# Cross-attention over 6272 keys: four PSUM banks for projections, one transposing DMA per head, a negated running minimum

## The chip, the cores and the metric

The kernel runs on one core of a Trainium2 chip. The metric is the device time of one execution, in microseconds (us); lower is better. The engines are named as in the profile: PE is TensorE (PEld its weight loads), DVE is VectorE, ACT is ScalarE, POOL is GpSimd, SP is SyncE, which here issues every DMA.

## The reference

One layer with 64 query tokens of width 512 and a context of 6272 tokens of width 512, all fp32:

```
q = LN(x) @ wq        (32 heads of 128, rotary positions, scale 1/sqrt(128))
k = ctx @ wk, v = ctx @ wv     (8 heads of 128; k with rotary positions)
scores = q k^T + mask;  attn = softmax(scores);  y = x + (attn v) @ wo
y2 = y + gelu(LN(y) @ ((w1, w2 product) * sparse_mask) + b2)
out = four-stream mixing of LN(y2): RMS-normed logits, 50 Sinkhorn iterations
      of a 4x4 matrix for each token, a 128x128 branch, a gate
```

Four query heads share one key/value head, so each key/value head sees 4 x 64 = 256 query rows, that is two query tiles of 128 rows.

## The kernel before, in words

**Blocks, units and slots.** The context is walked in 7 blocks (`b`) of 896 keys (7 tiles of 128). Within a block there are 4 units (`g`), each with two key/value heads, and a unit has two slots: `s = 0` and `s = 1`, one for each head. Head number over the whole run is `h = 8b + 2g + s`, 56 in all. The softmax is online: for each head a running maximum `m_run` and sum `l_run` are kept for both query tiles, and the output `acc` is scaled by a factor `fac` each time.

**Split arithmetic.** A product of fp32 matrices is made as three matmuls of a high and a low part (`split_matmul`, L457 to L461). So each operand is first split: the high part by a copy on ACT, the low part by a subtraction on DVE or POOL.

**The projections of a unit** come in four pieces for the keys (one head by half a block, 12 matmuls of 448 columns) and four for the values (two key tiles, 24 matmuls of 256 columns; the last piece has one tile, 12). In slot `s = 0` PE projects the values of its own unit, in slot `s = 1` the keys of the next unit, with `fill(i)`, i = 0 to 3. A key piece is multiplied by cosines and sines on DVE (`k_rope`, L1030 to L1032), added on POOL (L884), copied to `kt_hi` on ACT (L719) and subtracted to `kt_lo` on POOL (L889). A value piece is copied to `v_hi` on ACT (L712) and subtracted to `v_lo` on DVE (L1040). All pieces go through two PSUM banks, `p_kv[i % 2]`, so that piece i waits until piece i - 2 has been read.

**The softmax of a head**, for query tile i = 0, 1: PE makes the scores in two PSUM banks for each tile (`p_s`, four banks in all). DVE adds the mask and takes the maximum in one instruction (L1064), with a copy of the old maximum ahead of it and a difference and a negation behind it (L1063, L1070, L1071). ACT takes the exponential of the difference (`fac`, L736) and of the scores (L738), and writes them, lifted by 32768, as an fp16 high plane (L745); DVE writes the fp16 low plane (L1047). SP sends both planes of a tile through a transposing DMA into `turned` (L356), one DMA for each tile. ACT turns the result into `pt_hi` and `pt_lo` (L728), first four key tiles, then three, in the same slot; PE multiplies it with the values into `p_o` in the next slot (`pe_pv`).

**Order.** There is no scheduler: each engine runs its own list, written out slot by slot in `pe_slot`, `act_slot`, `dve_slot` and the SP block, and semaphores join them. POOL runs `rotate(...)` for pieces 0 to 3. The first block (`b = 0`) also projects the queries and splits the weights. The last slot multiplies w1 with w2 (`pe_mix`) where others project keys. In `s = 0` the list of ACT ends with pt part 0, `v_hi` 2, pt part 1, `v_hi` 3. The middle five blocks are a hardware loop (`Fori`) on PE, ACT, DVE and POOL. After the last block come the output projection and the rest of the layer, some 120 us of mostly small steps.

Of the kernel before, what the change touches and what calls it, by code (L numbers as in the profile page):

```python
# [14 lines left out]
F16 = mybir.dt.float16  # L15
ALU = mybir.AluOpType
# [3 lines left out]
P = 128  # L20
# [69 lines left out]
def perceiver(nc, A):  # L90
    with ExitStack() as ctx:
# [43 lines left out]
        turned = place("turned", [P, 2, KT, 2, P], F16, R_TURNED)  # L135
# [40 lines left out]
        m_run = sb("m_run", [P, 16])  # L176
        m_old = sb("m_old", [P, 16])
        m_neg = sb("m_neg", [P, 16])
        m_drop = sb("m_drop", [P, 16])
# [46 lines left out]
        p_s = ps("p_s", [P, 2, 2, 512])  # L226
        p_kv = [ps(f"p_kv{i}", [P, 512]) for i in range(2)]
# [34 lines left out]
        max_negated = sem("max_negated")  # L262
        max_dropped = sem("max_dropped")
        max_kept = sem("max_kept")
# [5 lines left out]
        probs_turned = [sem(f"probs_turned{i}") for i in range(2)]  # L270
# [50 lines left out]
        def _(sp):  # L321
# [65 lines left out]
            for h in range(HKV):  # L387
# [8 lines left out]
                for i in range(2):  # L396
                    turn_probs(h, i)
# [11 lines left out]
            def sp_block(b):  # L409

                for h in range(HKV):
                    if h == HKV - 1:
                        load_mask(b + 1)
                    for i in range(2):
                        turn_probs(HKV * b + h, i)
# [17 lines left out]
            for h in range(HKV * (NB - 1), HKV * NB):  # L433
# [9 lines left out]
                for i in range(2):  # L443
                    turn_probs(h, i)
# [18 lines left out]
        def pe_project_k(pe, b, g, i):  # L463
# [14 lines left out]
            for c in range(DC):  # L478
                w = slice(head * DH, (head + 1) * DH)
                last = split_matmul(p_kv[i % 2][:, 0:HB], wk_hi[:, c, w], wk_lo[:, c, w],  # L480
# [3 lines left out]
        def pe_project_v(pe, b, g, i):  # L484

            u = UNITS * b + g
            if i >= 2:
                need(pe, v_lo_ready, 4 * u + i - 1)
            else:
                need(pe, k_products, 4 * u + i + 3)  # L490
            if i == 0 and isinstance(b, int) and b == 0:
                pe.wait_ge(w_lo_ready, 2 * g + 2)
            for j, t in enumerate(v_tiles(i)):
                for c in range(DC):
                    k = slice(t * P, (t + 1) * P)
                    w = slice(g * 2 * DH, (g + 1) * 2 * DH)
                    last = split_matmul(p_kv[i % 2][:, j * 2 * DH:(j + 1) * 2 * DH], ct_hi[:, c, k], ct_lo[:, c, k],
# [16 lines left out]
        def pe_scores(pe, b, g, s, i):  # L514
# [7 lines left out]
            need(pe, scores_masked, 2 * h + i - 1)  # L522
# [13 lines left out]
        def pe_pv(pe, h, s, p, v_count):  # L536
# [3 lines left out]
            if p == 0:  # L540
                need(pe, acc_added, h)
# [848 lines left out]
```

## Time and profile before

| what | value |
|---|---|
| median of 3 runs | 1146.02 us (1139.64 to 1148.05) |
| the profiled execution: its own time | 1142.72 us |
| its span, first to last instruction | 1140.9 us |
| PE busy | 980.1 us, 86% |
| DVE busy | 781.4 us, 68% |
| ACT busy | 587.9 us, 52% |
| POOL busy | 346.2 us, 30% |
| mean granted TensorE clock | 0.93 of full |

Busy time is time in which at least one instruction of the engine runs. A matmul's record overlaps the next one's, so the distance between starts tells what one costs, and busy PE is not PE at its peak. The table says which engine has the most work, and not which wait ends last in a stage; the rows further down are for that.

### The profile page before, as it was taken

To read this page: it belongs to the slowest core of one execution; us is meant where nothing else is said; L and a number is where in the kernel's file an instruction comes from. 1 tells how busy PE (TensorE), PEld (TensorE's weight loads), DVE (VectorE), ACT (ScalarE), POOL (GpSimd) and SP (SyncE) were. 2 spreads that over 40 slices of the span, in tenths; PEclk is the share of its full clock that TensorE was granted. 3 is DMA by queue.
4 is the path that set the end of the run, shared out by engine and by line. 5 is a ranking of instruction groups with operands and counts; after the bars stand their busy time and mean duration, and the time that the engine had idled before them with its cause. 6 is when DMAs were issued, how large, how long until landed. Compare 5 with 4: busy or idle time off the path is not lost.

```text
span 1140.9 us, 18256 instructions
## 1 busy us (share of the span) xinstructions
PE 980.1 (86%) x6152; PEld 900.4 (79%) x6152; DVE 781.4 (68%) x1785; ACT 587.9 (52%) x971; POOL 346.2 (30%) x268
## 2 busy tenths in 40 slices
PE   5999998999989999999989999899998999799200
PEld 5989997888978888988889888889888889756100
DVE  5766768667767677677676677776678667441777
ACT  3545665655656557556556565656666556430100
POOL 3354343232233231333222333222333322300200
PEclk9989999999999999899989999899998999899655
DMA  9343673343242433442252432443244342760000
GB/s 285 74 105 100 160 171 68 84 93 65 66 99 59 83 64 80 84 97 58 52 113 57 95 74 48 97 99 69 58 97 119 59 65 55 228 194 1 0 0 5
DMA packets 253147, 99.18 MB, mean 87 GB/s; under 512 B 206833, under 2 KB 244593, under 8 KB 253105
## 3 DMA queue, kind: packets, MB, share of 16 engines
q1 hardware_dynamic: 253104, 98.64, 38.3%
q8 instruction: 23, 0.38, 0.1%
q14 instruction: 20, 0.16, 0.0%
HBM read 47.11 MB, written 0.13 MB: 41 GB/s over the span
## 4 chain that ended last, share of the span: by engine, by line
DVE 32%; PE 20%; issue 15%; ACT 14%; DMA 11%; POOL 5%; SPq 1%; DVEq 1%; ACTq 0%; POOLq 0%
DMA turned<-planes 9%; DVE planes L1047 9%; DVE rs L1032 4%; DVE rc L1030 4%; DVE rs L1031 4%; PE p_kv L459 3%; ACT pt_lo L728 3%; PE p_kv L461 3%; PE p_kv L460 3%; ACT scores L738 3%; PE p_kv L655 2%; ACT planes L745 2%; ACT pt_hi L728 2%; POOL rc L884 2%; DVE l_run L1079 2%
## 5 line engine op out<-in xcount | busy, mean ns | idle before, releaser
L884 POOL TENSOR_TENSOR rc<-rc,rs 128x448 f32<-128x448 f32 x112 | 174.9, 1561 | 536.1 <-DVE rs L1032 536.1
L459 PE MATMUL p_kv<-ct_hi,wk_hi 128*128 128x448 f32 x448 | 180.0, 402 | 60.8 <-DVE rs L1032 55.2
L459 PE MATMUL p_kv<-wv_hi,ct_hi 128*128 128x256 f32 x784 | 222.7, 284 | 1.4 <-DVE v_lo L1040 1.4
L460 PE MATMUL p_kv<-wv_lo,ct_hi 128*128 128x256 f32 x784 | 222.3, 284 | 0.0
L461 PE MATMUL p_kv<-wv_hi,ct_lo 128*128 128x256 f32 x784 | 222.1, 283 | 0.0
L1040 DVE TENSOR_TENSOR v_lo<-p_kv,v_hi 128x512 fp32r<-128x512 f32 x112 | 70.0, 625 | 163.3 <-ACT v_hi L712 163.3
L719 ACT ACTIVATE kt_hi<-rc 128x448 fp32r<-128x448 f32 x112 | 64.7, 578 | 218.2 <-POOL rc L884 218.2
L461 PE MATMUL p_kv<-ct_hi,wk_lo 128*128 128x448 f32 x448 | 175.5, 392 | 0.0
L460 PE MATMUL p_kv<-ct_lo,wk_hi 128*128 128x448 f32 x448 | 174.8, 390 | 0.0
L1047 DVE SCALAR_TENSOR_TENSOR planes<-scores,planes 128x896 f16<-128x896 f32 x112 | 145.2, 1301 | 28.3 <-ACT planes L745 26.7
L459 PEld LDWEIGHTS p_kv<-ct_hi,wk_hi 128*128 128x128 f32 x448 | 91.4, 204 | 84.6 <-DVE rs L1032 72.9
L889 POOL TENSOR_TENSOR kt_lo<-rc,kt_hi 128x448 fp32r<-128x448 f32 x112 | 130.3, 1164 | 89.7 <-ACT kt_hi L719 89.7
L459 PEld LDWEIGHTS p_kv<-wv_hi,ct_hi 128*128 128x128 f32 x784 | 151.0, 193 | 1.8 <-DVE v_lo L1040 1.8
L460 PEld LDWEIGHTS p_kv<-wv_lo,ct_hi 128*128 128x128 f32 x784 | 151.0, 193 | 0.0
L461 PEld LDWEIGHTS p_kv<-wv_hi,ct_lo 128*128 128x128 f32 x784 | 150.9, 193 | 0.0
L728 ACT ACTIVATE pt_hi<-turned 128x1024 fp32r<-128x1024 f16 x112 | 105.4, 941 | 62.0 <-DMA turned<-planes 56.0
L1064 DVE CUSTOM_DVE_ANT_0 scores<-p_s,mask_sb,m_run 128x896 f32<-128x896 f32 x112 | 128.4, 1146 | 0.0
L459 PE MATMUL p_o<-pt_hi,v_hi 128*128 128x256 f32 x392 | 112.6, 287 | 5.1 <-issue 5.1
L738 ACT ACTIVATE scores<-scores,m_neg 128x896 f32<-128x896 f32 x112 | 115.3, 1030 | 0.0
L461 PE MATMUL p_o<-pt_hi,v_lo 128*128 128x256 f32 x392 | 111.8, 285 | 0.0
L460 PE MATMUL p_o<-pt_lo,v_hi 128*128 128x256 f32 x392 | 111.8, 285 | 0.0
L745 ACT ACTIVATE planes<-scores 128x896 f16<-128x896 f32 x112 | 106.5, 951 | 5.2
(146 smaller groups left out, 1767.2 us busy)
## 6 DMA issues: line engine op xcount, KB each, us to landing
ctx_raw<-in_ctxT SPq DMA_DIRECT2D x49, 256.0 KB, 3.9
stage<-in_wq SPq DMA_DIRECT2D x16, 512.0 KB, 6.7
cos_sb<-in_cosT SPq DMA_DIRECT2D x7, 448.0 KB, 4.4
sin_sb<-in_sinT SPq DMA_DIRECT2D x7, 448.0 KB, 4.5
mask_sb<-in_mask SPq DMA_DIRECT2D x14, 224.0 KB, 3.6
wo_ct<-in_wo SPq DMA_DIRECT2D x1, 2304.0 KB, 14.7
stage<-in_wk SPq DMA_DIRECT2D x4, 512.0 KB, 4.8
stage<-in_wv SPq DMA_DIRECT2D x4, 512.0 KB, 4.5
```

The source lines that it names most:

```text
L459: nc.tensor.matmul(out, w_hi, x_hi, start=start, stop=False)
L460: nc.tensor.matmul(out, w_hi, x_lo, start=False, stop=False)
L461: return nc.tensor.matmul(out, w_lo, x_hi, start=False, stop=stop)
L719: nc.scalar.activation(kt_hi[:, i // 2, f * HB:(f + 1) * HB], rc[:, i % 2, 0:HB], ACT.Copy).then_inc(k_hi_ready, 1)
L728: nc.scalar.activation(dst[:, tiles, :].rearrange("p t n -> p (t n)"), turned[:, plane, tiles, :, :].rearrange("p t i q -> p (t i q)"), AC ...
L738: nc.scalar.activation(scores[:, i, :], scores[:, i, :], ACT.Exp, bias=m_neg[:, col:col + 1], accum_out=rsum[:, col:col + 1]).then_inc(pro ...
L745: nc.scalar.activation(planes[:, i, 0, :], scores[:, i, :], ACT.Copy, scale=LIFT).then_inc(plane_hi_ready, 1)
L884: nc.gpsimd.tensor_tensor(rc[:, i % 2, 0:HB], rc[:, i % 2, 0:HB], rs[:, i % 2, 0:HB], ALU.add).then_inc(k_rotated, 1)
L889: nc.gpsimd.tensor_tensor(kt_lo[:, i // 2, f], rc[:, i % 2, 0:HB], kt_hi[:, i // 2, f].bitcast(F32), ALU.subtract).then_inc(k_lo_ready, 1)
L1040: nc.vector.tensor_tensor(v_lo[:, tiles, :].rearrange("p t n -> p (t n)"), p_kv[i % 2][:, 0:n * 2 * DH], v_hi[:, tiles, :].bitcast(F32).re ...
L1047: nc.vector.scalar_tensor_tensor(out=planes[:, i, 1, :], in0=scores[:, i, :], scalar=LIFT, in1=planes[:, i, 0, :], op0=ALU.mult, op1=ALU.s ...
L1064: nc.vector.tensor_tensor_reduce(out=scores[:, i, :].rearrange("p (f n) -> p f n", f=2), in0=p_s[:, i, :, 0:HB], in1=mask_sb[:, :].rearran ...
```

## The change

1. **PSUM.** `p_s` shrinks from four banks to two, which both query tiles use in turn; `p_kv` grows from two banks to four, one for each piece. A key piece waits for the value piece with its number to be read, and the other way round. Scores of tile 1 now wait for the masking of tile 0.
2. **Running minimum.** The masking instruction computes the negated score and the minimum of the negated scores, reading the old value from one half of `n_run` and writing the new one to the other, by the parity of the block. The copy, the difference and the negation go; the exponentials take scale -1 and the value as bias. For that the block number must be known when the program is built, so the loops of ACT and DVE are written out five times. PE and POOL keep theirs. The two small instructions on `l_run` become two fused ones.
3. **Transposition.** One DMA for each head turns the planes of both tiles: twice the bytes in one instruction. It waits for both tiles' low planes.
4. **The pt conversion** is cut by query tile in place of key tiles (four instructions of 896 elements), and moves to the head of ACT's list in the next slot, ahead of that slot's exponentials. `pe_pv` part 0 waits for all four.
5. **Order.** PE: scores 0, fill 0, scores 1, (in `s = 1`: fill 1), pv part 0, the next fill, pv part 1, the rest. DVE and ACT follow it as the diff shows.

```
-        p_s = ps("p_s", [P, 2, 2, 512])
-        p_kv = [ps(f"p_kv{i}", [P, 512]) for i in range(2)]
+        p_s = ps("p_s", [P, 2, 512])
+        p_kv = [ps(f"p_kv{i}", [P, 512]) for i in range(4)]
...
-            def turn_probs(h, i):
-                sp.wait_ge(planes_ready, 2 * h + i + 1)
+            def turn_probs(h):
+                sp.wait_ge(planes_ready, 2 * h + 2)
                 need(sp, pt_hi_ready, 2 * h)
                 need(sp, pt_lo_ready, 2 * h)
-                sp.dma_start_transpose(turned[:, :, :, i, :].rearrange("p a t q -> p (a t) q"),
-                                       planes[:, i, :, :].rearrange("p a k -> p (a k)")).then_inc(probs_turned[i], 16)
+                sp.dma_start_transpose(turned[:, :, :, :, :].rearrange("p i a t q -> p (i a t) q"),
+                                       planes[:, :, :, :].rearrange("p i a k -> p (i a k)")).then_inc(probs_turned, 16)
...
         def pe_project_k(pe, b, g, i):
-            if i >= 2:
-                need(pe, k_products, 4 * u + i - 1)
-            else:
-                need(pe, v_lo_ready, 4 * (u - 1) + i + 3)
+            need(pe, v_lo_ready, 4 * (u - 1) + i + 1)
...
         def pe_project_v(pe, b, g, i):
-            if i >= 2:
-                need(pe, v_lo_ready, 4 * u + i - 1)
-            else:
-                need(pe, k_products, 4 * u + i + 3)
+            pe.wait_ge(k_products, 4 * u + i + 1)
...
         def pe_scores(pe, b, g, s, i):
-            need(pe, scores_masked, 2 * h + i - 1)
+            need(pe, scores_masked, 2 * h + i)
...
         def pe_pv(pe, h, s, p, v_count):
-            pe.wait_ge(pt_hi_ready, 2 * h + p + 1)
-            pe.wait_ge(pt_lo_ready, 2 * h + p + 1)
             if p == 0:
+                pe.wait_ge(pt_hi_ready, 2 * h + 2)
+                pe.wait_ge(pt_lo_ready, 2 * h + 2)
                 need(pe, acc_added, h)
...
             pe_scores(pe, b, g, s, 0)
-            pe_scores(pe, b, g, s, 1)
-            if prev:
-                pe_pv(pe, h - 1, psn, 0, v_count)
             fill(0)
...
+            pe_scores(pe, b, g, s, 1)
+            if s == 1:
+                fill(1)
+            if prev:
+                pe_pv(pe, h - 1, psn, 0, v_count)
+            fill(1 + s)
             if prev:
                 pe_pv(pe, h - 1, psn, 1, v_count)
-            for i in range(1, VPIECES):
+            for i in range(2 + s, VPIECES):
                 fill(i)
...
-        def act_pt(act, h, p):
-            if p == 0:
-                for i in range(2):
-                    act.wait_ge(probs_turned[i], 16 * (h + 1))
-            need(act, pv_done, 2 * (h - 1) + p + 1)
+        def act_pt(act, h, i):
+            act.wait_ge(probs_turned, 16 * (h + 1))
+            need(act, pv_done, 2 * h)
+            q = slice(i * P, (i + 1) * P)
             for plane, dst, ready in ((0, pt_hi, pt_hi_ready), (1, pt_lo, pt_lo_ready)):
-                nc.scalar.activation(dst[:, tiles, :].rearrange("p t n -> p (t n)"),
-                                     turned[:, plane, tiles, :, :].rearrange("p t i q -> p (t i q)"), ACT.Copy,
-                                     scale=1.0 / LIFT).then_inc(ready, 1)
+                nc.scalar.activation(dst[:, :, q], turned[:, i, plane, :, :], ACT.Copy, scale=1.0 / LIFT).then_inc(ready, 1)
...
         def act_exp(act, b, g, s, i):
-            act.wait_ge(max_dropped, n + 1)
-            nc.scalar.activation(fac[:, col:col + 1], m_drop[:, col:col + 1], ACT.Exp).then_inc(factor_ready, 1)
-            act.wait_ge(max_negated, n + 1)
-            nc.scalar.activation(scores[:, i, :], scores[:, i, :], ACT.Exp, bias=m_neg[:, col:col + 1],
-                                 accum_out=rsum[:, col:col + 1]).then_inc(probs_ready, 1)
+            act.wait_ge(scores_masked, n + 1)
+            nc.scalar.activation(fac[:, c], n_run[:, (b + 1) % 2, c], ACT.Exp, bias=n_run[:, b % 2, c], scale=-1.0
+                                 ).then_inc(factor_ready, 1)
+            nc.scalar.activation(scores[:, i, :], scores[:, i, :], ACT.Exp, bias=n_run[:, b % 2, c], scale=-1.0,
+                                 accum_out=rsum[:, c]).then_inc(probs_ready, 1)
...
             def act_slot(b, g, s, prev=True, last=False):
                 split_ctx(1, 6)
-                for i in range(2):
-                    act_exp(act, b, g, s, i)
-                    act_plane(act, b, g, s, i)
-                if start and h + 2 < HKV:
-                    w_hi(h + 2)
+                if prev:
+                    act_pt(act, h - 1, 0)
+                    act_pt(act, h - 1, 1)
+                act_exp(act, b, g, s, 0)
+                act_plane(act, b, g, s, 0)
                 if s == 0:
                     if prev:
                         act_k_hi(act, b, g, 3)
                     act_v_hi(act, b, g, 0)
+                act_exp(act, b, g, s, 1)
+                act_plane(act, b, g, s, 1)
+                if start and h + 2 < HKV:
+                    w_hi(h + 2)
...
-                    act_pt(act, h, 0)
                     act_v_hi(act, b, g, 2)
                     split_ctx(0, 2, 3)
-                    act_pt(act, h, 1)
                     act_v_hi(act, b, g, 3)
...
-                nc.vector.tensor_copy(m_old[:, c], m_run[:, c]).then_inc(max_kept, 1)
                 nc.vector.tensor_tensor_reduce(out=scores[:, i, :].rearrange("p (f n) -> p f n", f=2),
-                                               in0=p_s[:, i, :, 0:HB], in1=mask_sb[:, :].rearrange("p (f n) -> p f n", f=2),
-                                               scale=1.0, scalar=m_run[:, c], op0=ALU.add, op1=ALU.max,
-                                               accum_out=m_run[:, c]).then_inc(scores_masked, 1)
-                dve.wait_ge(scores_masked, n + 1)
-                dve.wait_ge(max_kept, n + 1)
-                nc.vector.tensor_tensor(m_drop[:, c], m_old[:, c], m_run[:, c], ALU.subtract).then_inc(max_dropped, 1)
-                nc.vector.tensor_scalar(m_neg[:, c], m_run[:, c], -1.0, None, ALU.mult).then_inc(max_negated, 1)
+                                               in0=p_s[:, :, 0:HB], in1=mask_sb[:, :].rearrange("p (f n) -> p f n", f=2),
+                                               scale=-1.0, scalar=n_run[:, (b + 1) % 2, c], op0=ALU.add, op1=ALU.min,
+                                               accum_out=n_run[:, b % 2, c]).then_inc(scores_masked, 1)
...
             def dve_slot(b, g, s, prev=True, last=False):
                 mask_scores(b, g, s, 0)
-                mask_scores(b, g, s, 1)
-                if s == 0 and prev:
-                    k_rope(b, g, 3)
-                plane_low(b, g, s, 0)
                 if s == 0:
-                    plane_low(b, g, s, 1)
+                    if prev:
+                        k_rope(b, g, 3)
+                    plane_low(b, g, s, 0)
+                    mask_scores(b, g, s, 1)
                     fill(0)
                 else:
                     fill(0)
-                    plane_low(b, g, s, 1)
+                    mask_scores(b, g, s, 1)
+                    plane_low(b, g, s, 0)
+                    fill(1)
+                plane_low(b, g, s, 1)
...
                 keep_sums(h, g, s)
-                if prev:
-                    acc_add(h - 1, ph)
-                fill(1)
-                split_ctx(0, 0, 1)
-                fill(2)
-                split_ctx(0, 2, 3)
-                if s == 0 or last and g == UNITS - 1:
-                    fill(3)
-                split_ctx(0, 4, 5)
+                if s == 0:
+                    fill(1)
+                    if prev:
+                        acc_add(h - 1, ph)
+                    split_ctx(0, 0, 1)
+                    fill(2)
+                    split_ctx(0, 2, 3)
+                    fill(3)
+                    split_ctx(0, 4, 5)
+                else:
+                    fill(2)
+                    acc_add(h - 1, ph)
+                    if last and g == UNITS - 1:
+                        fill(3)
```

## Rows read from the trace of the kernel before

**Rows 1.** Busy time by stretch: the second, the fourth and the last block.

```profile
core 0: us, PE busy (x) PEld busy (x) DVE busy (x) ACT busy (x) POOL busy (x), PEclk, DMA share, GB/s
187.40:326.20 138.80, 127.65 (x810) 119.16 (x809) 98.58 (x199) 82.80 (x137) 45.40 (x34) 0.97 0.37 77
...
465.10:601.60 136.50, 127.28 (x810) 119.00 (x809) 98.56 (x199) 81.64 (x136) 44.08 (x33) 0.96 0.37 77
...
874.70:1016.80 142.10, 130.41 (x794) 115.40 (x793) 89.21 (x186) 79.61 (x130) 38.54 (x28) 0.96 0.46 109
```

**Rows 2.** PE in order of time, one unit: start, length, [idle before <-releaser].

```profile
497.78 0.38 PE L533 MATMUL p_f<-ident,fac 128*128 128x128 f32 x2
...
506.38 0.28 PE L459 MATMUL p_kv<-wv_hi,ct_hi 128*128 128x256 f32 x1
...
513.58 0.38 PE L533 MATMUL p_f<-ident,fac 128*128 128x128 f32 x2
...
517.66 0.37 PE L459 MATMUL p_kv<-ct_hi,wk_hi 128*128 128x448 f32 x1
...
520.09 0.28 PE L459 MATMUL p_o<-pt_hi,v_hi 128*128 128x256 f32 x1
...
528.30 0.47 PE L459 MATMUL p_kv<-ct_hi,wk_hi 128*128 128x448 f32 x1 [1.76 <-DVE rs L1032]
...
530.84 0.38 PE L533 MATMUL p_f<-ident,fac 128*128 128x128 f32 x2
```

**Rows 3.** Chain of waits through that unit, in order: start, length, what.

```profile
504.89 3.06 DVE planes L1047 x2
507.97 4.20 DMA turned<-planes
...
518.61 0.09 ACT fac L736
...
520.85 0.08 DVE planes L1047
...
521.86 0.62 DVE rc L1030
...
523.78 1.09 DVE planes L1047
524.87 1.04 DVE l_run L1079
...
526.36 0.62 DVE rc L1030
...
528.32 1.16 POOL rc L884
529.51 0.59 ACT kt_hi L719
530.24 1.15 POOL kt_lo L889
```

**Rows 4.** Busy time by stretch, around a transposing DMA issued at 521.97.

```profile
521.90:523.10 1.20, 1.20 (x8) 1.11 (x7) 1.19 (x3) 0.99 (x2) 0.00 (x0) 1.00 0.00 0
523.10:524.10 1.00, 0.96 (x5) 0.57 (x4) 0.96 (x3) 0.00 (x0) 0.27 (x1) 1.00 1.01 195
524.10:525.30 1.20, 1.20 (x7) 1.10 (x7) 1.20 (x2) 0.00 (x0) 1.20 (x1) 1.00 1.14 212
```

**Rows 5.** ACT in order of time: a pt conversion, and a second `fac`.

```profile
513.20 1.04 ACT L728 ACTIVATE pt_lo<-turned 128x1024 fp32r<-128x1024 f16 x1
514.15 0.58 ACT L712 ACTIVATE v_hi<-p_kv 128x512 fp32r<-128x512 f32 x1
...
520.73 0.18 ACT L736 ACTIVATE fac<-m_drop 128x1 f32<-128x1 f32 x1
```

**Rows 6.** DVE in order of time: the masking of one tile.

```profile
517.23 1.14 DVE L1064 CUSTOM_DVE_ANT_0 scores<-p_s,mask_sb,m_run 128x896 f32<-128x896 f32 x1
518.30 0.08 DVE L1064 DVE_READ_ACCUMULATOR2_ANT m_run<- 128x1 f32 x1
```

**Rows 7.** ACT in order of time, last block, slot h = 54.

```profile
996.40 1.06 ACT L728 ACTIVATE pt_hi<-turned 128x1024 fp32r<-128x1024 f16 x1 [9.36 <-DMA turned<-planes]
```

More of the change, by code:

```diff
@@ L269, in perceiver @@
         planes_ready = sem("planes_ready")
-        probs_turned = [sem(f"probs_turned{i}") for i in range(2)]
+        probs_turned = sem("probs_turned")
         b2_loaded = sem("b2_loaded")
@@ L442, in _ @@
                     load_wo(2)
-                for i in range(2):
-                    turn_probs(h, i)
+                turn_probs(h)
             sp.wait_ge(v_projected, 16 * NB)
@@ L525, in pe_scores @@
                 k = slice(f * HB, (f + 1) * HB)
-                last = split_matmul(p_s[:, i, f, 0:HB], qt_hi[:, q], qt_lo[:, q], kt_hi[:, s, k], kt_lo[:, s, k], True, True)
+                last = split_matmul(p_s[:, f, 0:HB], qt_hi[:, q], qt_lo[:, q], kt_hi[:, s, k], kt_lo[:, s, k], True, True)
             last.then_inc(scores_ready, 1)
@@ L686, in _ @@
             pe.wait_ge(dve_step, DVE_XNT2)
-            for bank, half in zip((p_o, p_s[:, 1, 1, :]), halves()):
+            for bank, half in zip((p_o, p_kv[2]), halves()):
                 for c in range(DC):
@@ L788, in split_ctx @@
                             ctx_hi(b + 1, t)
-                start = isinstance(b, int) and b == 0
+                start = b == 0
                 split_ctx(1, 6)
-                for i in range(2):
-                    act_exp(act, b, g, s, i)
-                    act_plane(act, b, g, s, i)
-                if start and h + 2 < HKV:
-                    w_hi(h + 2)
+                if prev:
[3 more added lines that the diff above has]
+                act_plane(act, b, g, s, 0)
                 if s == 0:
@@ L825, in _ @@
             act_block(0, first=True)
-            with act.Fori(1, NB - 1) as b:
+            for b in range(1, NB - 1):
                 act_block(b)
             act_block(NB - 1, last=True)
+            act_pt(act, 8 * NB - 1, 0)
+            act_pt(act, 8 * NB - 1, 1)
             for k, half in enumerate(halves()):
@@ L1078, in keep_sums @@
                 need(dve, sums_kept, 2 * h)
-                nc.vector.tensor_tensor(l_run[:, c], l_run[:, c], fac[:, c], ALU.mult).then_inc(sums_kept, 1)
-                dve.wait_ge(sums_kept, 2 * h + 1)
-                nc.vector.tensor_tensor(l_run[:, c], l_run[:, c], rsum[:, c], ALU.add).then_inc(sums_kept, 1)
+                for i in range(2):
+                    c = slice(2 * (2 * g + s) + i, 2 * (2 * g + s) + i + 1)
+                    nc.vector.scalar_tensor_tensor(out=l_run[:, c], in0=l_run[:, c], scalar=fac[:, c], in1=rsum[:, c],
+                                                   op0=ALU.mult, op1=ALU.add).then_inc(sums_kept, 1)
             def acc_scale(h, head):
@@ L1171, in _ @@
             dve_block(0, first=True)
-            with dve.Fori(1, NB - 1) as b:
+            for b in range(1, NB - 1):
                 dve_block(b)
```

64 lines of the change are left out of this document (27 added, 37 removed).

## Prediction, made before the changed kernel was timed

> **What bounds the kernel now.** I read the busy time by block first. A middle block takes 136.5 us, in which PE is busy for 127.3 [rows 1]. That looks like a PE bound, but records of matmuls overlap, so I went to PE in order of time [rows 2]. One unit runs from the spread of the factor at 497.78 to the one at 530.84: 33.06 us, 15.80 for slot 0 and 17.26 for slot 1. What PE itself needs follows from distances between starts. Sixty value matmuls take 513.58 - 506.38 = 7.20, so 0.12 each; twelve of 448 columns take 520.09 - 517.66 = 2.43 [rows 2]. A unit has 84 of the first kind for values (10.08) and 42 for pv (5.04), and six dozens of the second, four for keys and two for scores (14.58), with 0.28 for the spreads: 30.0 us. So PE has 3 us of slack in 33, and 1.76 of it shows at 528.30, where key piece 3 waits for the rope of piece 1 to free its bank.
>
> What fills the 33 us is in the chain of waits [rows 3]. In slot 0: both low planes on DVE, then 4.20 us of transposing DMA, then the pt conversions, the last value pieces, and the next slot's masking. In slot 1: exponentials, planes, rope of pieces 0 and 1, then POOL, ACT, POOL on the keys that the next unit's scores need. PE is on it only for a few scores. So the unit is bound by a loop through ACT, DVE, SP's DMA and POOL, and the reader should ask of each edit whether it shortens that loop, not whether PE is freed.
>
> **Four banks (gain on PE, up to the floor).** The wait of 1.76 us goes, since piece 3 no longer waits for piece 1. PE could then run a unit in 30.0 us. The price is that scores of tile 1 wait for the masking of tile 0. A masking takes 518.30 + 0.08 - 517.23 = 1.15 us [rows 6], and PE has a fill of 2.43 or 2.88 us between, so it is covered; without the fill it would be some 1.5 us a slot.
>
> **The running minimum.** Copy, difference and negation go: about 0.3 us of DVE a tile, and the first exponential starts 1.2 after the start of the masking in place of 518.61 - 517.23 = 1.38 [rows 3, 6]. The factor's exponential now carries a second operand; its cost isn't shown, between 0 and 0.1, and I take 0. The written-out loops of ACT and DVE I cost at 0, within 1 us either way for each of the four back edges: units on both sides of an edge differ by less than the 2.3 us by which the blocks of [rows 1] do.
>
> **The transposition.** Issued at 521.97, the DMA moves nothing until about 523.1, then runs at a DMA share of 1.01 to 1.14 and 195 to 212 GB/s [rows 4]: the 16 engines are full. A tile's two planes are 2 x 128 x 896 x 2 bytes = 459 KB, 2.2 us at 208 GB/s. The time before it (1.15) and behind it is paid once, the 2.2 twice: 4.0 + 2.1 = 6.1 us for both tiles, from the last low plane to the landing, where now the last tile alone takes 4.20 [rows 3]. Bounds: 4.2, if twice the bytes cost nothing, and 8.2, if the instruction works like two in series. I take 6.1, as the full engines say.
>
> **The order, as a loop.** The pt conversions of head h - 1 now stand ahead of the exponentials of head h on ACT, and the DMA of head h waits for both of its low planes. So each slot is a closed chain: pt, exponential 0, exponential 1, planes, DMA, pt. The pieces: four conversions of 896 elements, each 0.85 (1024 take 514.15 - 513.20 = 0.95 [rows 5]), 3.4 in all; factor to low plane 520.85 - 518.61 = 2.24; low plane 521.86 - 520.85 = 1.01, 1.12 to the DMA's issue [rows 3]; factor to next factor 520.73 - 518.61 = 2.12 [rows 3, 5].
> Slot 0: 2.24 to low plane 0, 1.01 for it, then the masking of tile 1, which DVE has behind it: 1.2, then 2.24, 1.12, DMA 6.1 and 0.1, pt 3.4: 17.4 us.
> Slot 1: DVE does low plane 0 at 2.24, the rope of piece 1 from 3.25 for 523.78 - 521.86 = 1.92, so low plane 1 could start at 5.17. But ACT has finished plane 1 at 4.24 and copies `kt_hi` 0, and 530.24 - 529.51 = 0.73 later POOL starts `kt_lo`, at 4.97, for 1.15 us. DVE and POOL hold each other up in these operations: two low planes took 3.06 with POOL beside them where one alone takes 1.09 (so the second took 1.97), and the small `l_run` took 1.04 [rows 3]. So low plane 1 starts at 6.12: 6.12 + 1.12 + 6.1 + 0.1 + 3.4 = 16.8 us.
> A unit: 34.2 us, against 33.06, with PE waiting some 4 us of it. The stall of piece 3 is replaced by waits of PE at the first pv and at the scores.
>
> **What the old loop pays and the new doesn't.** Units with the context split (seven copies on ACT, seven subtractions on DVE) and stretches of lower granted clock (0.94 to 0.97 by block [rows 1]) lengthen a block now: 136.5 or 138.8 is more than 4 x 33.06 = 132.2. In the new loop ACT and DVE are idle during the 6.1 us of DMA, which holds the split of seven tiles up to 0.3 us, and PE has 4 us of slack for the clock. So a block is 4 x 34.2 + 0.3 = 137.1.
>
> **The sum.** Blocks 2 to 6 span 187.4 to 874.7 [rows 1], 687.3 us; after, 5 x 137.1 = 685.5: -1.8. The last block takes 142.1 [rows 1]; in it ACT waits 9.36 us for a transposition behind weight loads [rows 7]. In the new order the planes are ready some 5 us later in their slot, and PE does two of the four products of w1 and w2 ahead of that pv, and not behind it. I take -5, between -9.4 and 0. The first block, full of query projections and weight splits, I leave as it is, give or take 5: its keys pass through POOL, where `w_lo` and `rotate_q` stand between, as now. The rest has only other bank names. Together -6.8 on the profiled execution's 1142.7 us, which is 1136; the median of the runs shown is 3.3 above that execution, so 1139 us.
>
> **Rivals.**
> *A. No collision in slot 1* (faster). If DVE gets its low plane in ahead of POOL, or POOL's copy comes later, slot 1 is 0.95 shorter, 24 units: -23, 1116 us. For it: 4.97 against 5.17 is a narrow race. Against: POOL comes first by these rows.
> *B. The long transposition moves faster* (faster). The destination of one tile's DMA now is runs of 128 fp16 with gaps, and becomes one run of 3584 for each partition. If that makes the engines faster, 4.3 us of moving could become 2.9, and a unit 34.2 - 2.8 = 31.4: 24 x -2.8 = -67, 1072 us; the floor of PE, 30.0, would give 1040. Against it: the engines are full at the same rate in every transposition, and only the cutting of rows changes. The Trainium skill ("DMA: Bandwidth & Descriptors", section "Latency and other measured facts") speaks for this rival: a transposing DMA with a non-contiguous middle dimension reaches 261 GB/s there, a contiguous one 350 to 400. By that rule the sum would be an estimate near 1070; the 208 GB/s here are below both figures, so the trace does not bear the rule out yet.
> *C. ACT's queue or POOL's ports hold pt back* (slower). `kt_hi` of piece 2 stands on ACT ahead of the next slot's pt. By the rows it ends at 12.4 in slot 1 and the DMA lands at 13.3. If POOL loses its turn twice more to DVE (1.0 to 1.15 each), pt starts 1.2 late and the low planes of slot 0 slip 0.3: 1.5 a unit, +36, 1175 us. It decides from a delay of 0.9 us in POOL's chain.
> *D. The transposition is two in series* (slower): 8.2 for 6.1, 4.2 a unit less 0.5 for what overlaps: 24 x 3.7 = +89, 1228 us. Against it: 507.97 was issued 2 us behind another and still landed in 4.20, so starting and moving do overlap.
> *E. The banks do what they say*, and the loop isn't closed as I think, since pt is ready early. Then PE's 30.0 is the bound; it is the floor under B and shares its chance.
>
> **How the numbers follow.** Forecast 0.38, A 0.17, B and E 0.13, C 0.22, D 0.10. The forecast's own range is 1120 to 1158 (the bounds of the last block, 5 either way for the first, and 0.1 for each factor). The range of 8 in 10 leaves out D and most of B: 1085 to 1190. A measurement can't tell less than about 1% from no change. Faster by over 1% (below 1134.6): A, B and a tenth of the forecast, 0.35. Within 1%: most of the forecast and a little of A and C, 0.35. Slower by over 1%: C, D, 0.30.
>
> **What would show it.** Right: units near 34 us in the middle blocks; the wait of key piece 3 gone; PE waiting at the first `p_o` matmul for `pt_lo`; ACT idle for 5 us or more ahead of pt, ended by the DMA; 6 us from the last low plane to the landing; the stall of `kt_lo` on PE at a unit's start grown to 2 or 3 us. Wrong: a DMA of 4 to 5 or of 8 us, a DVE low plane of 1.1 us in all slots, or exponentials that start long before T + 6 us in their slot (T: start of its scores), which would break the closed loop. A granted clock well below 0.88 would make PE the bound again and add to the slow side.

## The result, and the profile after

The changed kernel takes 1208.07 us (median of 4 runs, 1204.37 to 1212.76) against 1142.83 us for the kernel before: a ratio of 1.0575, 95% interval 1.0501 to 1.0649. It is slower, and outside the predicted range of 1085 to 1190. The profiled execution takes 1205.36 us, 62.6 more than that of before.

From the profile's page, TensorE's busy time, the packets with which instructions are loaded on `q8` (packets, MB, share), and three groups:

```profile
span 1203.6 us, 17183 instructions
...
PE 999.0 (83%) x6152; PEld 918.5 (76%) x6152; DVE 740.3 (62%) x1449; ACT 597.3 (50%) x971; POOL 328.9 (27%) x268
...
q8 instruction: 59, 0.97, 0.3%
...
L451 PE MATMUL p_kv<-ct_hi,wk_hi 128*128 128x448 f32 x448 | 167.3, 373 | 16.8 <-ACT ct_hi L745 10.1
L715 ACT ACTIVATE pt_hi<-turned 128x896 fp32r<-128x896 f16 x112 | 105.7, 943 | 137.6 <-DMA turned<-planes 137.6
...
L451 PE MATMUL p_s<-kt_hi,qt_hi 128*128 128x448 f32 x224 | 94.1, 420 | 49.2 <-POOL kt_lo L878 44.5
```

Busy time by block of keys, in the columns of [rows 1]:

```profile
0.00:221.00 221.00, 183.41 (x1093) 171.86 (x1094) 117.68 (x197) 96.97 (x157) 75.15 (x66) 0.88 0.47 120
221.00:359.90 138.90, 126.64 (x810) 118.33 (x808) 92.35 (x152) 82.65 (x135) 41.13 (x33) 0.98 0.38 75
359.90:504.70 144.80, 128.16 (x808) 120.30 (x809) 93.71 (x152) 82.97 (x135) 41.50 (x33) 0.95 0.36 74
504.70:650.20 145.50, 128.99 (x808) 121.01 (x808) 93.06 (x151) 82.96 (x135) 40.71 (x33) 0.94 0.35 75
...
938.70:1080.10 141.40, 131.49 (x793) 116.97 (x792) 84.68 (x141) 77.95 (x126) 36.97 (x29) 0.96 0.44 104
```

The wait of key piece 3 is gone, ACT waits 138 us for the transposition, and the chain through a middle unit is the one forecast: 34.1 us from spread to spread, and 6.10 us from the second low plane to the landing, where [rows 3] has 4.20.

```profile
551.30 0.84 ACT pt_lo L715
552.14 0.18 ACT fac L722
552.33 1.03 ACT scores L724 x2
...
555.38 1.15 DVE scores L1052
...
556.76 1.13 ACT scores L724 x2
...
557.92 0.96 ACT planes L731
...
558.90 1.10 DVE planes L1036
...
560.02 6.10 DMA turned<-planes
```

Yet blocks 3 to 6 take 143.8 to 145.5 us, and the first block ends at 221.0 in place of 187.4. This is the ledger, with markers at the first spread matmul of each block, in the profiled executions (us):

| | first block | blocks 2 to 6 | last block | tail and rest |
|---|---|---|---|---|
| before | 187.4 | 687.3 | 142.1 | 125.9 |
| forecast of the change | 0 | -1.8 | -5 | 0 |
| measured change | +33.6 | +30.4 | -0.7 | -0.7 |

**A stall at TensorE's branch.** Blocks are long where TensorE's loop begins again. PE in order of time, over the first return:

```profile
358.65 0.37 PE L453 MATMUL p_kv<-ct_hi,wk_lo 128*128 128x448 f32 x1
359.87 0.32 PE L519 MATMUL p_f<-ident,fac 128*128 128x128 f32 x1 [0.85 <-issue]
364.70 0.48 PE L519 MATMUL p_f<-ident,fac 128*128 128x128 f32 x1 [4.51 <-issue]
```

Two transposes of one spread, with one wait ahead of both, stand 4.8 us apart, and the wait is for "issue": for nothing but the next instruction. The branch itself (the sequencer's rows of line 612: how many, then ns min/median/max) is long too; four of the five are taken, the fifth, the 83 ns, leaves the loop:

```profile
L612 PEldq COMPARE_BRANCH  x5: 83/3547/3777, 355.8 to 935.6; - x5
```

In the kernel before, line 626:

```profile
L626 PEldq COMPARE_BRANCH  x5: 76/208/243, 322.5 to 871.7; - x5
```

The page of the kernel before has 23 instruction packets on `q8`, the changed kernel's 59: 36 more, 9 for each of the four returns.

The stall costs more than its length. The granted clock falls while TensorE idles, and behind the stall it is 0.50 (1.2 GHz of 2.4):

```profile
360.00:364.70 4.70, 0.19 (x2) 0.01 (x1) 0.92 (x2) 0.75 (x2) 2.81 (x3) 0.78 0.63 130
364.70:368.70 4.00, 4.00 (x14) 3.73 (x15) 1.58 (x4) 3.30 (x4) 0.00 (x0) 0.50 0.02 4
368.70:372.70 4.00, 4.00 (x28) 3.89 (x27) 3.41 (x5) 2.85 (x5) 1.36 (x2) 0.90 0.00 0
```

**A ring through the first block.** The chain of waits there no longer runs through TensorE's matmuls alone:

```profile
89.96 0.42 DVE rq L1005
...
91.33 0.79 POOL rq L862
92.14 0.42 ACT qt_hi L749
...
92.70 0.74 POOL qt_lo L866
93.44 2.37 POOL wk_lo L856
...
96.30 4.68 DMA stage<-in_wq
...
101.12 5.13 PE p_f L495 x32
106.25 0.48 PE p_s L451
...
113.73 1.17 DVE planes L1036
...
115.71 0.41 DVE rq L1005
```

The query rope feeds GpSimd; GpSimd, after the query, subtracts the weights; that frees the stage buffer for a load; and the next projection waits for it on TensorE, ahead of the scores of tile 1 (this order is new: before, the projection stood behind them). VectorE's next rope comes behind the planes of these scores. DVE waited 8.1 us for tile 1 here:

```profile
108.64 1.15 DVE L1052 CUSTOM_DVE_ANT_0 scores<-p_s,mask_sb,n_run 128x896 f32<-128x896 f32 x1 [8.09 <-PE p_s L453]
```

### The profile page after: what moved, and what is told of

The parts are those of the page before. It is cut to its first block, busy times and chain, and to the rows that moved or that the text cites. A ratio compares the mean times of both kernels' runs of the same rounds, so it can differ in the third digit from the quotient of the medians.

```text
span 1203.6 us, 17183 instructions
## 1 busy us (share of the span) xinstructions
PE 999.0 (83%) x6152; PEld 918.5 (76%) x6152; DVE 740.3 (62%) x1449; ACT 597.3 (50%) x971; POOL 328.9 (27%) x268
## 4 chain that ended last, share of the span: by engine, by line
DMA 24%; PE 21%; ACT 20%; DVE 19%; issue 11%; POOL 3%; SPq 1%; DVEq 0%; ACTq 0%; POOLq 0%
DMA turned<-planes 21%; ACT scores L724 6%; ACT pt_lo L715 5%; DVE planes L1036 5%; ACT planes L731 5%; PE p_f L495 3%; ACT pt_hi L715 3%; PE p_kv L451 3%; PE p_kv L452 2%; PE p_kv L453 2%; DVE scores L1052 2%; PE p_kv L641 2%; DMA stage<-in_wq 2%; DVE tt L1253 2%; DVE sums L1257 1%
## 5 line engine op out<-in xcount | busy, mean ns | idle before, releaser
L873 POOL TENSOR_TENSOR rc<-rc,rs 128x448 f32<-128x448 f32 x112 | 144.2, 1287 | 401.0 <-DVE rs L1021 398.7
L451 PE MATMUL p_kv<-wv_hi,ct_hi 128*128 128x256 f32 x784 | 234.7, 299 | 2.8 <-POOL wv_lo L856 2.8
L878 POOL TENSOR_TENSOR kt_lo<-rc,kt_hi 128x448 fp32r<-128x448 f32 x112 | 143.6, 1282 | 283.0 <-ACT kt_hi L705 283.0
L451 PE MATMUL p_kv<-ct_hi,wk_hi 128*128 128x448 f32 x448 | 167.3, 373 | 16.8 <-ACT ct_hi L745 10.1
L715 ACT ACTIVATE pt_hi<-turned 128x896 fp32r<-128x896 f16 x112 | 105.7, 943 | 137.6 <-DMA turned<-planes 137.6
L1052 DVE CUSTOM_DVE_ANT_0 scores<-p_s,mask_sb,n_run 128x896 f32<-128x896 f32 x112 | 128.7, 1149 | 72.1 <-PE p_s L453 71.3
L451 PEld LDWEIGHTS p_kv<-wv_hi,ct_hi 128*128 128x128 f32 x784 | 164.0, 209 | 5.0 <-issue 4.2
L452 PEld LDWEIGHTS p_kv<-wv_lo,ct_hi 128*128 128x128 f32 x784 | 163.4, 208 | 0.8
L451 PE MATMUL p_s<-kt_hi,qt_hi 128*128 128x448 f32 x224 | 94.1, 420 | 49.2 <-POOL kt_lo L878 44.5
L451 PE MATMUL p_o<-pt_hi,v_hi 128*128 128x256 f32 x392 | 114.3, 292 | 19.7 <-ACT pt_hi L715 17.2
L724 ACT ACTIVATE scores<-scores,n_run 128x896 f32<-128x896 f32 x112 | 115.3, 1029 | 0.0
```

The lines of the kernel that those rows point to most:

```text
L451: nc.tensor.matmul(out, w_hi, x_hi, start=start, stop=False)
L452: nc.tensor.matmul(out, w_hi, x_lo, start=False, stop=False)
L715: nc.scalar.activation(dst[:, :, q], turned[:, i, plane, :, :], ACT.Copy, scale=1.0 / LIFT).then_inc(ready, 1)
L724: nc.scalar.activation(scores[:, i, :], scores[:, i, :], ACT.Exp, bias=n_run[:, b % 2, c], scale=-1.0, accum_out=rsum[:, c]).then_inc(prob ...
L873: nc.gpsimd.tensor_tensor(rc[:, i % 2, 0:HB], rc[:, i % 2, 0:HB], rs[:, i % 2, 0:HB], ALU.add).then_inc(k_rotated, 1)
L878: nc.gpsimd.tensor_tensor(kt_lo[:, i // 2, f], rc[:, i % 2, 0:HB], kt_hi[:, i // 2, f].bitcast(F32), ALU.subtract).then_inc(k_lo_ready, 1)
```

## Experiments

Times are medians of 4 to 10 executions, the ratio is to the kernel before on the same chip, and "middle" is blocks 2 to 6. "First block" and "middle" come from the one profiled execution of each kernel, which can lie far from the median: pe_written_out's is 8.5 us below it, pe_shifted_before's 9.2 above. The first block of before_act_dve_out ends 4.4 us earlier than that of the kernel before, and its time is the same; so differences of some 4 us in these two columns say nothing.

| kernel | us | ratio (95%) | first block | middle |
|---|---|---|---|---|
| changed | 1208.07 | 1.0575 (1.0501-1.0649) | 221.0 | 717.7 |
| q_behind_scores | 1195.29 | 1.0460 (1.0381-1.0539) | 210.7 | 718.4 |
| pe_written_out | 1181.71 | 1.0363 (1.0297-1.0429) | 216.7 | 691.2 |
| before_act_dve_out | 1139.56 | 0.9995 (0.9968-1.0022) | 183.0 | 683.5 |
| two_transposes | 1109.93 | 0.9710 (0.9640-0.9780) | 222.8 | 640.6 |
| pe_shifted_after | 1168.99 | 1.0232 (1.0173-1.0291) | 215.2 | 686.9 |
| pe_shifted_before | 1150.52 | 1.0057 (1.0020-1.0095) | 188.8 | 700.3 |
| pe_shifted_far | 1177.50 | 1.0305 (1.0261-1.0349) | 216.6 | 693.5 |
| one_dma_in_before | 1191.96 | 1.0412 (1.0340-1.0485) | 194.7 | 724.6 |
| minimum_alone | 1117.43 | 0.9778 (0.9736-0.9820) | 186.5 | 665.1 |
| two_dmas_shifted_q | 1067.80 | 0.9350 (0.9294-0.9405) | 202.5 | 614.6 |
| first_block_reordered | 1047.54 | 0.9163 (0.9125-0.9201) | 182.8 | 615.0 |
| accidents_removed | 1147.56 | 1.0043 (1.0008-1.0079) | 192.5 | 686.7 |

### The branch, first three runs with two_transposes

**pe_written_out**, the changed kernel:

```diff
-            with pe.Fori(1, NB - 1) as b:
+            for b in range(1, NB - 1):
                 pe_block(b)
```

> The changed kernel with PE's middle blocks written out too, so that PE has no back edge. Theory 1: the branch itself costs (3.4 to 3.8 us in the branch, then 4.5 to 5.2 more ahead of the second spread, four times), with some 1 to 2 us of knock-on each: a middle block falls from 144.7 to 138 to 139 us, in all -22 to -28 us, some 1183. Theory 2: PE's code then has to stream in all the time, beside the transpositions, and some of the stall comes back in small pieces: -5 to -12 us. Theory 3: the stall is a transposition in the way of anything at that place: no change.

26 us faster by the medians; the middle of its profiled execution, its fastest, is 26.5 shorter.

**before_act_dve_out**, the kernel before with the same edit for `act.Fori` and `dve.Fori` alone.

> The kernel before with one part of the change alone: the middle blocks of ACT and DVE written out, PE and POOL still looping. Theory 1 (PE loses its loop's code because the other engines stream theirs through the same path): PE's branch takes 3 to 4 us here as well and blocks 3 to 6 grow by 5 to 6 us each, 1165 us. Theory 2 (PE's stall comes from PE's own loop body, its place or size, in the changed kernel): PE's branch stays at 0.2 us and the time at 1143, within 4.

No difference. So writing out ACT's and DVE's blocks costs nothing, and the stall belongs to TensorE's own loop. The change reorders that loop's body, but makes it no longer. What differs? The page of pe_written_out has 49 packets of 16 KB for TensorE's 2 x 6152 matmuls and weight loads and 262 sequencer instructions:

```profile
q8 instruction: 49, 0.80, 0.3%
```

12,566 / 49 = 256: a block of 256 instructions a packet. A pass of the loop is 1699 instructions (808 matmuls, 808 weight loads, 83 of the sequencer; 1707 in the kernel before), 6.64 blocks. It touches 7 or 8 blocks, depending on where it begins. (Where it begins in a block is worked out, not seen.) In the changed kernel 7 fewer instructions stand ahead of it, and the stall between the two spread transposes marks a block's end 4 instructions into the body. This gave the next three runs.

### The branch, by position

**pe_shifted_after** and **pe_shifted_far**, the changed kernel with 8 and with 56 transposes at TensorE's start, where it waits for `x`; **pe_shifted_before**, the kernel before with 56:

```diff
             pe.wait_ge(ident_loaded, 16)
+            keep_awake(8)
```

> The changed kernel with 8 extra 128x128 transposes on TensorE at its very start, ahead of its first real instruction, where it waits 6 us for x anyway; nothing else differs, and the loop body is the same to the instruction. In the trace of the changed kernel 16 KB instruction packets land once every 256 TensorE instructions, and the stall behind the branch stands between the first and the second pair of instructions of the body, so the body starts a handful of instructions before the end of a 16 KB block. Its 1699 instructions are 6.64 blocks: from there they touch 8 blocks; in the kernel before the same loop starts 7 instructions later, just past that boundary, and its 1707 instructions (6.67 blocks) touch 7. Block theory: shifted by some 15 instructions the loop touches 7 blocks, is held whole, the branch falls from 3.4-3.8 us to 0.2 us, no 16 KB packets land between the second block and the last, and the time falls by 22 to 30 us, to about 1178-1186. Rival (the new body itself, its waits and order of instructions, stalls at the branch wherever it stands): the branch stays at 3.5 us and the time at 1208, give or take 5.

> The kernel before with 56 extra transposes on TensorE at its very start and nothing else; they cost at most 56 x 0.1 = 6 us less the 6 us that TensorE waits for x. Block theory: the loop starts some 110 instructions past a boundary, 110 + 1707 is over 7 x 256 = 1792, it touches 8 blocks, and the kernel before gets the stall that it never had: branches of 3.5 us, 16 KB packets through the middle blocks, 20 to 30 us slower, 1160 to 1172. Rival (the stall belongs to the changed body): within 3 us of 1141, branches of 0.2 us.

> The changed kernel with 56 extra transposes on TensorE at its very start instead of 8: its loop starts some 108 instructions past a block boundary, and 108 + 1699 = 1807 is over 1792, so it touches 8 blocks as the changed kernel does, but the next boundary is 148 instructions behind the branch and not 4. This prices the two stalls apart. In the changed kernel the branch takes 3.4 to 3.8 us, of which some 3 are covered by matmuls already queued, and the second stall, 4.5 to 5.2 us, stops the spread. If the second stall is the cost (4 times about 5 us, with what follows from it), this run has branches of 3.5 us and little loss: 2 to 4 us a block over the 8-transpose version, 1175 to 1188. If the branch itself is the cost, it stays at 1200 to 1210.

The branch in pe_shifted_after, and its packets on the page:

```profile
L613 PEldq COMPARE_BRANCH  x5: 76/207/243, 349.8 to 899.0; - x5
```

```profile
q8 instruction: 23, 0.38, 0.1%
```

In pe_shifted_before, whose program differs from the kernel before in nothing but idle transposes:

```profile
L627 PEldq COMPARE_BRANCH  x5: 83/3296/3830, 324.7 to 885.3; - x5
```

```profile
q8 instruction: 60, 0.98, 0.3%
```

The position alone makes and unmakes the stall, in both kernels: 8 transposes took 39 us off the changed kernel, more than the 22 to 30 expected (its middle is 30.8 shorter; 5.8 more are in the first block, which no run explains, and 4.3 of them stand in pe_written_out and pe_shifted_far too). A loop that touches 7 blocks of 16 KB runs without one packet; one of the same length that touches 8 is loaded anew in every pass. The Trainium skill ("Runtime: NRT & Kernel Launch", section "Instruction fetch mechanics") gives TensorE 128 KiB, eight blocks of 256 instructions, and says that a taken branch to a target outside the current two-page window waits for a load. The block's size agrees with 12,566 / 49; a window of two pages does not, since 7 blocks were held.

The loop that fits is also better than no loop: the changed kernel has a ratio of 1.0363 (1.0297 to 1.0429) with TensorE's blocks written out, and of 1.0232 (1.0173 to 1.0291) with its loop shifted. Why writing them out costs these 1.3%, no run shows.

The size was wrong for pe_shifted_before (20 to 30 us expected; a ratio of 1.0057 measured, some 6 us; the middle is 13.0 longer in its profiled execution, the slowest of ten), and pe_shifted_far shows why. Its branch is longer than the changed kernel's, yet it loses only 6.6 us in the middle to pe_shifted_after, and 1.3 to 1.6 us of idle TensorE stand ahead of each spread behind a return:

```profile
L613 PEldq COMPARE_BRANCH  x5: 83/4278/4486, 349.4 to 907.1; - x5
```

The branch runs ahead of the matmuls: in the changed kernel it starts at 355.82, and queued matmuls keep TensorE busy until 359.0. That hides most of it. What hurts is the second load, when the next block's end follows within 4 instructions: the changed kernel loses 24 us more in its middle than pe_shifted_far, where it is 148 instructions further.

### The transposition and the loop

**two_transposes**, the changed kernel with a DMA for each tile, and ACT waiting for its tile's own; **one_dma_in_before**, the kernel before with one for both, which lays `turned` out by tile as the changed kernel does (the pt conversions, 1.05 and 0.83 us, keep their length):

```diff
-                sp.wait_ge(planes_ready, 2 * h + 2)
...
-                sp.dma_start_transpose(turned[:, :, :, :, :]..., planes[:, :, :, :]...
+                for i in range(2):
+                    sp.wait_ge(planes_ready, 2 * h + i + 1)
...
+                    sp.dma_start_transpose(turned[:, i, :, :, :]..., planes[:, i, :, :]...
```

> The changed kernel with a transposing DMA for each tile again, issued as soon as that tile's low plane is ready; everything else as changed. Theory 1 (closed loop of pt, exponentials, planes, DMA): from the last low plane to the landing 4.2 us in place of 6.1, so a unit falls by nearly 2 x 1.9 us, from 34.1 to 30.5 to 31, near PE's 30.0: 26 units, -85 to -100 us, some 1115. Theory 2 (another wait takes over at once, POOL's keys or the banks): a unit stays above 32.5, -45 us or less.

> The kernel before with one transposing DMA a head for both query tiles, and neither the banks nor the negated minimum. Loop theory: the transfer of 6.1 us starts when the second low plane is done and ScalarE's first cast waits for all of it, where it waited for a transfer of 4.2 us; in the kernel before each unit ran at 33.1 us with the chain closed through the DMA of the second tile, so a unit becomes about 2 x 1.9 us longer at most and 1.9 us at least where the second slot has 1 us to spare: 34.5 to 37 us a unit, 1180 to 1225, most likely 1190. Rival (the transfer is hidden behind the key pieces on TensorE and the shared banks set the unit, 33.1 us): 1141 give or take 6, and the gain of the other runs came from the banks alone.

The loop theory holds both ways. Units fall to 30.3 us with two transfers, which is the 30.0 that the prediction worked out as TensorE's own need, so the loop itself may be shorter still. With one transfer in the kernel before they grow from 33.1 to 35.1 us and more. In that kernel the chain has the same 6.1 us for both tiles, in one_dma_in_before:

```profile
676.35 6.10 DMA turned<-planes
```

The first block of two_transposes still ends at 222.8, so its loss isn't the transposition's. Its branches are the longest, 3.9 to 4.9 us, but the second stall is shorter than the 4.5 to 5.2 us of the changed kernel, in all four returns 2.6 to 2.7; why, no run shows:

```profile
351.03 0.48 PE L520 MATMUL p_f<-ident,fac 128*128 128x128 f32 x1 [2.73 <-issue]
```

**minimum_alone**, the kernel before with the negated minimum, and so with ACT's and DVE's blocks written out:

```diff
-                nc.vector.tensor_copy(m_old[:, c], m_run[:, c]).then_inc(max_kept, 1)
...
-                                               scale=1.0, scalar=m_run[:, c], op0=ALU.add, op1=ALU.max,
+                                               scale=-1.0, scalar=n_run[:, (b + 1) % 2, c], op0=ALU.add, op1=ALU.min,
...
-                nc.vector.tensor_tensor(m_drop[:, c], ...
-                nc.vector.tensor_scalar(m_neg[:, c], ...
```

> The kernel before with the negated running minimum alone (with ScalarE's and VectorE's middle blocks written out, which by itself gave a ratio of 0.9995). Copy, difference and negation are gone, some 0.3 us of VectorE a tile, and the first exponential starts 0.15 us earlier: with two tiles a slot on the closed chain at most 0.6 us a unit, 17 us in 28 units, if the chain through VectorE binds; nothing if the shared banks bind (key piece 3 waiting for piece 1). I expect -4 to -15: 1128 to 1140. If it gives over 20, the gain of the version with two transfers (1110, with the branch stall in it) belongs in good part to this and not to the banks.

-25.8 us: more than expected. Units fall from 33.1 to 32.2. DVE in order of time in the kernel before, between one masking [rows 6] and the next:

```profile
518.41 0.16 DVE L1070 TENSOR_TENSOR m_drop<-m_old,m_run 128x1 f32<-128x1 f32 x1
518.49 0.15 DVE L1071 TENSOR_SCALAR m_neg<-m_run 128x1 f32<-128x1 f32 x1
518.58 0.15 DVE L1063 COPY m_old<-m_run 128x1 f32<-128x1 f32 x1
518.66 1.15 DVE L1064 CUSTOM_DVE_ANT_0 scores<-p_s,mask_sb,m_run 128x896 f32<-128x896 f32 x1
```

0.25 us of DVE lie between them, four times a unit: 1.0 us, and the unit gave back 0.9. That each counts in full is my reading: the chain of waits of the kernel before goes through these small instructions in both slots. No run takes them apart. I had taken only the 0.15 us by which the first exponential comes earlier.

### The first block, and the sum

**q_behind_scores**, the changed kernel, with the projection behind both scores, as in the kernel before:

```diff
             fill(0)
-            if isinstance(b, int) and b == 0 and h < HKV - 1:
-                need(pe, acc_scaled, h)
-                pe_project_q(pe, h + 1)
             pe_scores(pe, b, g, s, 1)
+            if isinstance(b, int) and b == 0 and h < HKV - 1:
+                need(pe, acc_scaled, h)
+                pe_project_q(pe, h + 1)
```

> The changed kernel, with one thing moved: in the first block PE projects the queries of the next head behind the scores of tile 1, not ahead of them. Theory 1 (head of line in the first block): the first block lost 33.6 us against the kernel before because scores of tile 1 stood behind a projection that waits for its weights; with them ahead the first block ends at 190 to 200 us instead of 221, and the time falls by 20 to 30 us, to some 1183. Theory 2 (the first block is held by POOL's weight splits and by the closed loop): less than 8 us, 1200 or more.

12.8 us: half of what was expected, and the first block 10.3 shorter. Between 60 and 200 us DVE's waits for scores fall from 37.8 us to 10.6, but TensorE's for the load into the stage buffer only from 7.4 to 5.1: that wait stayed in the ring.

**two_dmas_shifted_q** joins this with two_transposes and the 8 transposes.

> The changed kernel with a transposing DMA per tile again, the first block's query projection behind the scores of the second tile, and the 8 transposes at the start. If the three causes add, it is 1110 (two transfers alone) less 22 to 30 for the branch (whose stall there was 3.9 to 4.9 us) less 8 to 12 for the first block: 1068 to 1080. If the block theory is wrong it stays at 1098 to 1102.

1067.8: the causes nearly add. One by one the three edits took 98.1, 39.1 and 12.8 us off the changed kernel, 150.0; together they take 140.3. A middle block now shows TensorE busy for nearly all of it, at full clock:

```profile
331.00:454.00 123.00, 121.73 (x810) 116.00 (x810) 92.96 (x151) 82.18 (x136) 41.80 (x33) 1.00 0.41 86
```

**first_block_reordered**, the same, with `w_hi(h + 2)` behind plane 0 on ACT, the copy of key piece 1 there ahead of the query's, and on POOL:

```diff
-                rotate_q(2 * g + 1)
...
                     w_lo(2 * g + 2)
+                rotate_q(2 * g + 1)
                 rotate(nb, ng, 0)
                 if g < UNITS - 1:
-                    rotate_q(2 * g + 2)
+                    w_lo(2 * g + 3)
                 rotate(nb, ng, 1)
                 if g < UNITS - 1:
-                    w_lo(2 * g + 3)
+                    rotate_q(2 * g + 2)
```

> The version with two transfers a head, shifted and with the query projection behind the scores (1067.8), and in the first block alone: ScalarE's cast of the next head's weights moved from behind plane 1 to behind plane 0, and GpSimd's low part of the weights and of key piece 1 moved ahead of the query rotation. Theory: the first block is a ring of its own, query rope on VectorE, query and weight subtraction on GpSimd, load of the stage buffer that this frees, projection on TensorE; the changed order lengthened it (units of 45 to 48 us, against 38.6 to 40), and moving the weight subtraction ahead takes 2 to 5 us out of each of three units: first block ends at 188 to 197 in place of 202.5, 1054 to 1062. Rival (the loss there is TensorE's order and the stages' loads, not GpSimd's queue): within 4 us of 1068, or later, since the queries' low part now comes 2.4 us later and the next scores wait for it.

1047.5 us, 8.4% below the kernel before, and the fastest here. The first block ends at 182.8, 19.7 earlier, more than expected. TensorE's waits for the stage load, 3.5 us in two_dmas_shifted_q, are gone, and its clock in the first block is 0.98, where that run had 0.94 and the changed kernel 0.88. Which of the moves does it, no run shows.

```profile
0.00:182.80 182.80, 164.94 (x1101) 156.75 (x1102) 115.75 (x197) 96.77 (x157) 76.17 (x66) 0.98 0.59 146
```

**accidents_removed** is the change with its one transfer a head, and with the shift, the projection behind the scores and this order.

> The change as it was, one transfer a head, four banks, negated minimum, with the two terms that the prediction had at 0 taken out by other means: the loop shifted off the block boundary by 8 transposes, and the first block in the order that ended it at 182.8 us. If the forecast's loop of 34.2 us a unit is right and only these two terms were missing, the time is 1169 (shifted) less 15 to 32 for the first block: 1137 to 1154, which is the forecast's 1139 or a little over. If something else in the middle or last block was missed it stays over 1160.

1147.56 us, middle 686.7 where the prediction had 685.5. With the two missing terms out by other means, the change comes near the forecast: its profiled execution is 10.5 us above the 1136 of the sum, with 5.1 too many in the first block, 4.7 in the last and 1.2 in the middle. It gains nothing. The first block's new order is an edit of its own, which the kernel before hasn't had.

## Why the prediction was wrong

**Right.** The loop pt, exponentials, planes, DMA, pt: 34.2 us a unit forecast, 34.1 to 34.3 in its steady units. (By the spreads, the units on either side of a block's edge take 31.0 to 32.9 and 35.9 to 38.2 us in pe_shifted_after; by ACT's first factor of a unit, all 20 middle units take 33.7 to 35.9.) The DMA for both tiles: 6.1 forecast, 6.1 measured. The middle blocks without the stall: 685.5 against 686.7 to 686.9. TensorE's floor: 30.0 against 30.3. Of what would show it, piece 3's wait gone, pt waiting for the DMA and `kt_lo` at a unit's start (2.1 us) are in the rows; ACT's idle time ahead of pt is 4.5 us at most in blocks 3 to 6, not 5 or more, since value copies stand in it. Rivals A, B and D fell with the 6.1 and the 34.2; C's delay isn't in the steady units.

**Failed: "the written-out loops of ACT and DVE I cost at 0, within 1 us either way for each of the four back edges".** True of the loops it names (before_act_dve_out). But the edit also took 7 instructions out ahead of TensorE's loop, and I never asked what its own branch costs. That was 30.8 us in the middle blocks (717.7 - 686.9): 7.7 for each of four returns, 4.8 of them the second stall. pe_shifted_far puts 1.6 a return down to the first load; the rest I put down to the emptied queue and the low clock, which no run takes apart.

**Failed: "the first block ... I leave as it is, give or take 5".** It was +33.6. I wrote that its keys pass through POOL "as now" and didn't draw its ring, as I had for the middle unit; that scores 1 moved behind `pe_project_q` was in the diff, and it puts TensorE's waits for the stage load, 7.4 us in four, ahead of those scores. Of the 33.6, the order of queries and of GpSimd's and ScalarE's weights gives back 22.7 (215.2 to 192.5), and 5.8 go with the shift, little over the scatter. The last 5 stay open, and so does which of the bank edits made GpSimd's place in the ring matter: no run took the banks apart from the order of pieces.

**Failed, small: the last block's -5.** It was -0.7, and 125.1 us only with two transfers: it waits for the transposition as all others do.

The parts, by the middle blocks: minimum -22.2 (665.1), banks and new order with two transfers -50.5 (614.6), one transfer for two +72.3 (686.9), branch +30.8 (717.7): +30.4 in all. The sizes hold in this order of steps: one transfer for two costs 37.3 us in the kernel before (724.6), and the branch 26.0 with two transfers (640.6 - 614.6). So up to 72 us of gain went in an edit that looks like a saving of instructions.

## What to carry to other kernels

Where a loop is closed through a DMA, joining two transfers makes the loop longer by the time that the second part takes to move, here 2.1 us a head, though it saves an issue: start each part when its data is ready. Count a looped body in blocks of 256 instructions and where it begins; when a tiny edit ahead of it costs microseconds at each return, look at the branch's length and the instruction packets before looking for a cause in the body. Moving its start cost nothing here; writing the loop out gave back less. Draw the ring of waits for the first block by itself: a stage with other work has other bounds, and a few microseconds of waiting there also lower the clock.

## What the runs showed of the hardware

- TensorE's instructions come in packets of 16 KB, one for 256 (12,566 instructions, 49 packets). A looped body that touches 7 such blocks runs with no packet and a branch of 0.2 us; one of the same length that touches 8 is loaded again in each pass (36 packets more over four returns), with branches of 3.3 to 4.9 us.
- The branch executes ahead of some 3 us of queued matmuls, which cover most of it (changed kernel, 355.82 against 359.0). A second block's end 4 instructions on stalls for 4.5 to 5.2 us more, uncovered, and for 2.6 to 2.7 in two_transposes.
- Behind 4.5 us of idling TensorE the changed kernel had a clock of 0.50 from 364.7 to 368.7, and of 0.90 from there to 372.7.
- A transposing DMA of 918 KB took 6.1 us and of 459 KB 4.0, whether a tile's destination was one run for each partition (two_transposes) or runs with gaps (before): the layout made no difference.
